# A chunk's own state as one plain fp32 matmul in place of three fp32r passes

## The diff under test

The own state becomes one plain fp32 matmul of `b_cur` (a copy of B, in two halves) and `xdec`. The splits of `xdec` (ScalarE, GpSimd) and of B (VectorE) go, with their semaphores. `xdec` has two buffers, and GpSimd waits before writing one until the own state of two units ago has been made.

```diff
-        b_hi = sb("b_hi", [P, C, P], F32R)
-        b_lo = sb("b_lo", [P, C, P], F32R)
+        b_cur = sb("b_cur", [P, C, P])
...
-        xdec = sb("xdec", [P, HH, HD])
-        xdec_hi = sb("xdec_hi", [P, HH, HD], F32R)
-        xdec_lo = sb("xdec_lo", [P, HH, HD], F32R)
+        xdec = sb("xdec", [P, 2, HH, HD])
...
                 if c < C - 1:
-                    ge(pool, s_xdlo, n)
+                    ge(pool, s_stm, n - 1 if c else n)
                     ge(pool, s_xdt, U + 1)
-                    pool.tensor_tensor(xdec[:], xdt[:], bc(2), ALU.mult).then_inc(s_xdec, 1)
+                    pool.tensor_tensor(xdec[:, u % 2], xdt[:], bc(2), ALU.mult).then_inc(s_xdec, 1)
...
-            def xdec_split(g, u):
-
-                g, u = (g + 1, 0) if u == UNITS else (g, u)
-                if u % C < C - 1:
-                    ge(pool, s_xdhi, leaves_state(g, u) + 1)
-                    pool.tensor_tensor(xdec_lo[:], xdec[:], xdec_hi[:].bitcast(F32), ALU.subtract).then_inc(s_xdlo, 1)
...
-            def xdec_split(g, u):
-
-                g, u = (g + 1, 0) if u == UNITS else (g, u)
-                if u % C < C - 1:
-                    ge(act, s_xdec, leaves_state(g, u) + 1)
-                    ge(act, s_stm, leaves_state(g, u))
-                    act.activation(xdec_hi[:], xdec[:], ACT.Copy).then_inc(s_xdhi, 1)
...
+            def take_halves(dst, src, read, n_read, written, n_written):
+
+                ge(dve, read, n_read)
+                ge(dve, written, n_written)
+                for b in range(2):
+                    cs = slice(4 * b, 4 * b + 4)
+                    dve.tensor_copy(dst[:, cs], src[:, cs]).then_inc(s_bc, 1)
...
-                        take_split(b_hi, b_lo, b_nx, 5 * g + 7, s_stm, leaves_state(g, UNITS), s_xbv, At(g, 20, 2 * (6 + 5)))
+                        take_halves(b_cur, b_nx, s_stm, leaves_state(g, UNITS), s_xbv, At(g, 20, 2 * (6 + 5)))
...
-                    ge(pe, s_xdlo, leaves_state(g, u) + 1)
+                    ge(pe, s_xdec, leaves_state(g, u) + 1)
                     ge(pe, s_st, leaves_state(g, u))
                     if u == 0:
                         ge(pe, s_bc, At(g, 5, 5))
-                    three(p_st[:].rearrange("p h d -> p (h d)"),
-                          [(w[:, c], x[:].rearrange("p h d -> p (h d)"))
-                           for w, x in ((b_hi, xdec_hi), (b_hi, xdec_lo), (b_lo, xdec_hi))],
-                          True, True).then_inc(s_stm, 1)
+                    pe.matmul(p_st[:].rearrange("p h d -> p (h d)"), b_cur[:, c],
+                              xdec[:, u % 2].rearrange("p h d -> p (h d)"), start=True, stop=True).then_inc(s_stm, 1)
```

More of the change, by code:

```diff
@@ L214, in build @@
         s_xdec = sem("s_xdec")
-        s_xdhi = sem("s_xdhi")
-        s_xdlo = sem("s_xdlo")
         s_sthi = sem("s_sthi")
@@ L672, in _ @@
             d_factor(0, 0)
-            xdec_split(0, 0)
             def body(g):
@@ L679, in body @@
                         y_lo(U - 1)
-                        if u % C == 0:
-                            xdec_split(g, u)
                     if 0 < u % C < C - 1:
@@ L690, in body @@
                         split_lo(t)
-                    if not (is_last(g) and u == UNITS - 1):
-                        if u % C < C - 1:
-                            xdec_split(g, u + 1)
                     if not now:
@@ L890, in body @@
                         from_psum(now[0], 0)
-                    if u % C == 0 and not (is_first(g) and u == 0):
-                        xdec_split(g, u)
                     if u % C == 1:
@@ L908, in body @@
                         split_hi(t)
-                    if more and u % C < C - 1:
-                        xdec_split(g, u + 1)
                     square(g, u)
@@ L1148, in _ @@
             dve.wait_ge(s_zero, 2)
-            take_split(b_hi, b_lo, b_nx, 1, s_tmt, 8, s_xbv, 2)
+            take_halves(b_cur, b_nx, s_tmt, 8, s_xbv, 2)
             take_split(c_hi, c_lo, c_nx, 3, s_tmt, 8, s_silu, 2)
```

## What the kernel has to compute

```python
decay_states = jnp.exp(A_cumsum[..., -1:] - A_cumsum)
B_decay = Bch * jnp.transpose(decay_states, (0, 2, 3, 1))[..., None]
states = jnp.einsum('bclhn,bclhp->bchpn', B_decay, xch)       # each chunk's own state
...
new_states = jnp.einsum('bhij,bjhpn->bihpn', decay_chunk, states_cat)
...
Y_off = jnp.einsum('bclhn,bchpn->bclhp', Cch, states) * state_decay[..., None]
y = (Y_diag + Y_off).reshape(Bz, L, H, P) + D_residual
...
return y @ out_proj_w.T
```

## Baseline

| | |
|---|---|
| time, median of 3 runs | 2088.66 us (2087.57 to 2090.56) |
| span of the profiled execution | 2082.1 us |
| TensorE busy | 1926.4 us, 93% |
| VectorE busy | 1463.3 us, 70% |
| GpSimd busy | 1398.8 us, 67% |
| ScalarE busy | 1368.0 us, 66% |
| GpSimd `xdec_lo`, 112 subtractions | 169.8 us busy, 133.1 us idle before them |
| granted TensorE clock, 160 to 1980 us | 0.97 to 0.98 of full speed |

### One profiled run, no edit

The page is one execution under the profiler, slowest core; times in us unless marked ns, Lnnn a source line. Parts: engine busy times, 40 slices in busy tenths (PEclk is TensorE's granted clock), DMA queues, the critical chain, the costliest instruction groups (busy, mean ns, idle before and its releaser), DMA issues.

```text
span 2082.1 us, 32217 instructions
## 1 busy us (share of the span) xinstructions
PE 1926.4 (93%) x9532; PEld 1486.9 (71%) x9532; DVE 1463.3 (70%) x1592; ACT 1368.0 (66%) x2072; POOL 1398.8 (67%) x1137
## 2 busy tenths in 40 slices
PE   7789999899989999899998999899998999989897
PEld 5667777677767777677776777677776777767675
DVE  7786776868667685776767776677766777586665
ACT  4467666677657776667766676566765767666663
POOL 4367675777658676577856867577765868667674
PEclk9899999999999999999999999999999999999998
DMA  3222122222212122122212212221221222213111
GB/s 118 94 58 78 55 68 67 65 63 56 82 54 80 59 70 67 47 73 63 81 48 87 59 53 78 64 66 53 81 57 54 86 62 60 68 55 98 46 42 66
DMA packets 133505, 139.45 MB, mean 67 GB/s; under 512 B 16849, under 2 KB 86609, under 8 KB 133300
## 3 DMA queue, kind: packets, MB, share of 16 engines
q1 hardware_dynamic: 133300, 137.03, 22.0%
HBM read 98.32 MB, written 38.67 MB: 66 GB/s over the span
## 4 chain that ended last, share of the span: by engine, by line
PE 32%; DVE 28%; issue 23%; ACT 5%; POOL 5%; DVEq 1%; ACTq 0%; POOLq 0%
PE pa L1219 14%; DVE cv L957 10%; PE p_out L1219 5%; PE p_yd L1268 4%; DVE y_sb L1003 4%; DVE m_t L986 4%; DVE y_sb L1000 2%; DVE st L1020 2%; PE p_xb L1243 2%; DVE x_tm L969 2%; PE p_yo L1219 2%; DVE wo_lo L1044 2%; PE p_yo L1295 1%; PE p_seg L1256 1%; ACT m_t L760 1%
## 5 line engine op out<-in xcount | busy, mean ns | idle before, releaser
L1219 PE MATMUL pa<-xn_hi,w_hi 128*128 128x512 f32 x1160 | 486.3, 419 | 33.3 <-issue 32.5
L1219 PE MATMUL pa<-xn_lo,w_hi 128*128 128x512 f32 x1160 | 460.8, 397 | 0.0
L1219 PE MATMUL pa<-xn_hi,w_lo 128*128 128x512 f32 x1160 | 460.5, 397 | 0.0
L957 DVE SCALAR_TENSOR_TENSOR cv<-raw,w_par,cv 128x1023 f32<-128x1023 f32 (+2 forms) x240 | 389.0, 1621 | 42.4 <-ACT cv L741 36.7
L1000 DVE TENSOR_TENSOR y_sb<-p_yo,tm 128x512 f32<-128x512 f32 x112 | 77.2, 689 | 355.5 <-issue 333.0
L566 POOL TENSOR_TENSOR w_lo<-w_raw,w_hi 128x512 fp32r<-128x512 f32 x144 | 194.4, 1350 | 186.7 <-DVE cv L957 154.3
L986 DVE TENSOR_TENSOR m_t<-m_t,g_cur 128x512 f32<-128x512 f32 x256 | 280.9, 1136 | 27.3 <-ACT m_t L768 26.3
L1219 PEld LDWEIGHTS pa<-xn_hi,w_hi 128*128 128x128 f32 x1160 | 219.9, 190 | 107.2 <-issue 61.4
L586 POOL TENSOR_TENSOR xdt<-x_tm,tm 128x512 f32<-128x512 f32 x128 | 146.4, 1143 | 181.7 <-DVE x_tm L969 92.3
L1268 PEld LDWEIGHTS p_yd<-xdt,m_t 128*128 128x128 f32 x2048 | 239.3, 192 | 35.5 <-issue 29.1
L1268 PE MATMUL p_yd<-xdt,m_t 128*128 128x64 f32 x2048 | 256.5, 279 | 4.9 <-DVE m_t L986 4.0
(11 more groups left out here) (214 smaller groups left out, 3670.0 us busy)
## 6 DMA issues: line engine op xcount, KB each, us to landing
w_raw<-w_in SPq DMA_DIRECT2D x145, 260.0 KB, 2.8
sg_d<-sg_out SPq DMA_DIRECT2D x64, 512.0 KB, 3.3
sg_in<-sg_d SPq DMA_DIRECT2D x128, 256.0 KB, 2.7
wo_raw<-w_out SPq DMA_DIRECT2D x16, 1032.0 KB, 5.3
acc<-hidden SPq DMA_DIRECT2D x4, 512.0 KB, 5.3
tm_d<-x_tm SPq DMA_DIRECT2D x1, 2048.0 KB, 7.5
seg_r<-seg_d SPq DMA_DIRECT2D x128, 6.0 KB
seg_l<-seg_d SPq DMA_DIRECT2D x128, 6.0 KB
```

The lines of the kernel that those rows point to most:

```text
L957: dve.scalar_tensor_tensor(out=cv[:, j:L], in0=raw[:, 0:L - j], scalar=w_par[:, t.slot, 3 - j:4 - j], in1=cv[:, j:L], op0=ALU.mult, op1=AL ...
L1219: ins = pe.matmul(out, a, b, start=first and i == 0, stop=last and i == n - 1)
```

## Expected

The prediction took TensorE, busy 93% of the span, to set the pace: 24 us of added work less 28 us of waits given back, 4 us faster than 2089, so 2085 us, range 2066 to 2110.

## On the chip

New time over old: 0.984, so faster.

| | before | after |
|---|---|---|
| time, median of 4 runs | 2088.84 us (2087.57 to 2090.56) | 2056.29 us (2053.04 to 2057.56) |
| ratio, with its 95% interval | | 0.984 (0.982 to 0.986) |
| span of the profiled execution | 2082.1 us | 2054.7 us |

The kernel became 1.6% faster. The page of the kernel after shows TensorE with more work than before (1935.0 us for 1926.4) in a shorter span. The three other engines have less to do: VectorE 39 us, ScalarE 59 us, GpSimd 198 us.

A forecast was written before the change was run, and what follows sets the result against it.

The forecast's parts named there:

- 24 us more TensorE work: Own state on TensorE: 112 plain matmuls at 0.17 us more plus 56 following passes at 0.09 more make 24 us.
- 28 us of waits given back: TensorE's waits for other engines: 20 us from the segment bank, 5 from the others, perhaps 3 of copy waits.
- Work taken from the other engines counts only where TensorE now waits for them: Whole kernel: TensorE sets the pace, so relief of ScalarE, GpSimd and VectorE pays only at TensorE's present waits.
- three waits of the weight loads: TensorE's waits: 38 us for the segment bank, 25 for split output weights, 21 for VectorE's copies.
- Eight VectorE subtractions: Removed VectorE work, listed among what the change takes away, with no time given.
- 71 us of ScalarE roundings and 170 of GpSimd subtractions: Removed work: 112 ScalarE roundings of 0.63 us, 71 us, and 170 us of GpSimd subtractions.
- 20 us from ScalarE's segment bank: TensorE's 38 us wait for ScalarE to empty the bank: ScalarE comes earlier, so some 20 us return.
- own other side: Segment waits come from VectorE's gate, not ScalarE's load; nothing returns, time rises to 2110; chance of slower 0.37.
- 5 us of the output weights: TensorE's waits other than the segment bank, 25 us for split output weights among them: 5 us given back.
- For the copies the sum had 3 us: TensorE's 21 us of waits for VectorE's copies: the longer matmul covers part, perhaps 3 us.
- 5 us for a dearer first pass behind it: Output projection directly after the fp32 matmul, in about half of the units: first pass 0.48 instead of 0.39 us, 56 x 0.09.
- counts almost whole: TensorE, busy 93% of the span at near full clock: its own added work lengthens the time almost fully.

The follow-up runs named there:

- run 2: The changed kernel with 28 empty semaphore instructions at the start of TensorE's program, putting its loop back at the old place: 2075.05 us, ratio 0.9944.
- run 3: The kernel before with only the plain matmul (of the two high parts); all splits still made and waited for, one buffer: 2086.05 us, ratio 0.9992.
- run 8: The kernel before with the plain matmul and two half copies instead of the split of B; splits of `xdec` stay, waited for: 2061.10 us, ratio 0.9870.
- run 7: The changed kernel with all three splits (ScalarE, GpSimd, VectorE) put back as unused work, plain matmul and two buffers kept: 2087.88 us, ratio 0.9995.

## Afterwards

### Why the prediction was wrong

The prediction was 2085 us, from 24 us more TensorE work and 28 us of waits given back. The kernel took 2056.29. The main cause is the return of the programs to the start of their loop, at which TensorE came back sooner and VectorE, without the split of B, no later; the prediction had no term for it. TensorE's pauses there fell from 32.5 to 14.4 us, and the groups came 14 us sooner through their first units. Of the 27 us between the two traces, another 12 came in units 8 and 9 of the groups, from the splits of `xdec`. Moving TensorE's loop back to its old place, in the changed kernel, cost 19 us (2075.05); putting VectorE's split of B back cost 13 (2069.12). With both splits of `xdec` put back and only that of B gone the kernel still took 2060.64, ratio 0.9876 to the kernel before; with all of them back, all of the gain was gone (2087.88). Point by point:

**Its view of TensorE's idle time was too narrow; this is the step that failed.** "Work taken from the other engines counts only where TensorE now waits for them" was costed from three waits of the weight loads. The largest wait of the matmuls, 32.5 us of `issue` (idle time for which the profile shows no releaser) ahead of the first projection at five loop returns, was in the trace before and was left out. In the weight loads' view it stood too, within a row of 60.5 us in 123 waits, the longest of 7.0 us. The edit shortens TensorE's program ahead of the loop by 28 instructions. At a return TensorE then paused 2.9 us instead of 6.5, and went on before the second transfer of the instruction queue started rather than after it; run 2, with 28 empty instructions, brought the long pause back.

**The place alone was worth nothing, for there is a second chain.** With 64 empty instructions ahead of the unchanged kernel's program, the pauses fell to 2.8 us and the time stayed (2086.78, ratio 0.9999). VectorE's first sum in a group (`y_sb`) needs a product that TensorE makes early in the group, and also VectorE, which must end the last group's tail (two small sums are its end) and then pauses for 3.2 to 3.4 us at its own loop return. Counted from the end of the last group's y transposes, the first sum came at 16.6 us before the change, and TensorE's chain ended last. With TensorE's pause short and all else as before, VectorE's did, and it came at 16.1. Only with both early does it come at 13.0 to 13.9.

The short pause itself makes VectorE's tail later, 12.9 us instead of 10.6. GpSimd's first `xdec_lo` of a group waits for a rounding on ScalarE, and ScalarE takes up the group with TensorE's first segment product. So with the long pause this subtraction starts 13.4 to 13.8 us after the transposes, behind VectorE's tail; with only the loop moved it starts at 8.3 to 10.1 us, within it. GpSimd's timeline at one return before the change:

```profile
868.55 1.28 POOL L614 TENSOR_TENSOR xdec_lo<-xdec,xdec_hi 128x512 fp32r<-128x512 f32 x1 [6.44 <-ACT xdec_hi L781]
```

And at one with only the loop moved:

```profile
1359.07 1.38 POOL L615 TENSOR_TENSOR xdec_lo<-xdec,xdec_hi 128x512 fp32r<-128x512 f32 x1 [2.69 <-ACT xdec_hi L782]
```

This is VectorE's timeline at a return before the change: TensorE's long pause leaves it waiting for a product (6.23 us), and its two small sums are quick.

```profile
861.02 2.17 DVE L1058 TENSOR_TENSOR b_lo<-b_nx,b_hi 128x1024 fp32r<-128x1024 f32 x1
...
864.97 0.16 DVE L1190 TENSOR_TENSOR sq_tot<-sq_tot,sq 128x8 f32<-128x8 f32 x1
865.17 0.17 DVE L1192 TENSOR_TENSOR sq_tot<-sq_tot,sq 128x8 f32<-128x8 f32 x1
871.56 0.69 DVE L1008 TENSOR_TENSOR y_sb<-p_yd,xd 128x512 f32<-128x512 f32 x1 [6.23 <-PE p_yd L1268]
```

The unchanged kernel with only its loop moved, at another return: the sums take 1.2 us each, and what is left ahead of the first sum is VectorE's own pause (3.17 us of `issue`).

```profile
1355.25 2.21 DVE L1059 TENSOR_TENSOR b_lo<-b_nx,b_hi 128x1024 fp32r<-128x1024 f32 x1
...
1359.24 1.23 DVE L1191 TENSOR_TENSOR sq_tot<-sq_tot,sq 128x8 f32<-128x8 f32 x1
1360.51 1.19 DVE L1193 TENSOR_TENSOR sq_tot<-sq_tot,sq 128x8 f32<-128x8 f32 x1
1364.87 0.69 DVE L1009 TENSOR_TENSOR y_sb<-p_yd,xd 128x512 f32<-128x512 f32 x1 [3.17 <-issue]
```

The changed kernel: two half copies instead of the split, and only one sum is slow. So it is at three of the five returns; at the other two the subtraction `c_lo` just ahead of the sums is (2.3 us for 1.2). The tail ends at 10.5 to 10.7 us in all five.

```profile
1092.35 2.08 DVE L1029 COPY b_cur<-b_nx 128x512 f32<-128x512 f32 x2
...
1096.20 1.24 DVE L1167 TENSOR_TENSOR sq_tot<-sq_tot,sq 128x8 f32<-128x8 f32 x1
1097.48 0.17 DVE L1169 TENSOR_TENSOR sq_tot<-sq_tot,sq 128x8 f32<-128x8 f32 x1
1101.02 0.69 DVE L977 TENSOR_TENSOR y_sb<-p_yd,xd 128x512 f32<-128x512 f32 x1 [3.38 <-issue]
```

**"Eight VectorE subtractions" had no price in the prediction's sum, and with TensorE's pause short were the dearest of what was removed.** The split of B is about 1 us longer than the two half copies (3.1 for 2.08), and lies in VectorE's tail. The lateness also carries the end of the tail, the two 8-column sums above all, into GpSimd's subtractions, where a sum takes 1.2 us instead of 0.16. With the plain matmul and the splits of `xdec` kept, taking the split of B away brought 25 us (2086.05 to 2061.10); with both splits of `xdec` put back in the changed kernel, adding it cost 27 (2060.64 to 2087.88).

**The 71 us of ScalarE roundings and 170 of GpSimd subtractions were worth 4 to 8 us.** Putting both back cost 4.4 us by the medians (2060.64), 8 by the ratios to the kernel before. They give 2.0 us in each of six groups in units 8 and 9, where the wait for the split output weight falls from 2.42 to 1.10 us and the half clock behind it goes. But without them the end of VectorE's tail meets GpSimd again at each return, and unit 3 of a group starts 0.9 us later. Which of the two splits ends the wait in unit 9 was not separated; with the subtraction alone the stretch stayed 1.2 us longer than in the changed kernel.

**The 20 us from ScalarE's segment bank did not come.** The prediction gave back 20 of the 38 us that TensorE waits for ScalarE to empty this bank. The weight loads' wait for it rose from 38.0 to 40.9 us, and the matmuls' wait stayed (22.6 and 22.4). The prediction's own other side, that these waits are not set by ScalarE's load, was right in this (that VectorE sets them was not shown); yet the time fell, for reasons outside both. The 5 us of the output weights came (25.3 to 20.0). For the copies the sum had 3 us: the weight loads' wait fell by 9.5, the matmuls' own by 1.0.

**The matmul was mis-sized a little: 18 us of work, not 24.** Start to start it is 0.86 us for 0.69 to 0.70 (112 x 0.164). The 5 us for a dearer first pass behind it, in half of the units, were wrong: an output pass follows directly in 31 of the 112, and there the pair takes 1.09 us for 0.92, no more than 0.17 above. Even these 18 us do not show in the time: with the matmul alone changed TensorE was busy 13 us longer than in the unchanged kernel with a short pause, and the two took the same time (2086.05 and 2086.78). That TensorE's own work "counts almost whole" because it is busy 93% of the span did not hold in this comparison.

### What to carry to other kernels

List every idle row of the engine that sets the pace, the `issue` rows at loop returns too, before costing a change: an edit that changes the number of instructions ahead of a loop can move these pauses (here from 2.9 to 6.5 us each, with 28 instructions), and a run with empty instructions added shows how much of a result is that. Where two engines must meet at a return, shortening one chain can show nothing until the other is short as well (here 2086.05 us in run 3 with TensorE's pause short, 2061.10 in run 8 with the split of B gone as well), so test the parts together and each taken out of the whole, not only one at a time from the start. A shorter pause on one engine can also move another engine's work into a third one's tail (here GpSimd's subtraction, from 13.4 us or more after the last transposes to 8.3 to 10.1). A small operation at the end of an engine's tail can cost what its neighbour takes (here 1.2 us instead of 0.16): look at its duration there, not at its median.

### What the runs showed of the hardware

- Return to the start of the loop over the groups: TensorE stood 2.5 to 3.2 us or 6.2 to 6.9 us, by the place of the loop alone (28 empty instructions moved it from the one to the other), and VectorE 3.15 to 3.4 us.
- VectorE's sum of 8 columns took 0.16 us alone (before, 864.97 us) and 1.2 us beside a GpSimd subtraction, ending within 0.03 us of its end (run 7, 868.49 and 869.76 us).
- A TensorE wait of 2.28 to 2.42 us in unit 9 was followed by passes at a granted clock of 0.50 (0.63 us), one of 1.10 us by passes at 1.00 (0.39 us). The length of the wait alone does not decide it: in the changed kernel three waits of 2.27 us in unit 1 (ending at 631.2, 1116.2 and 1358.2 us) were followed by a granted clock of 1.00.
- GpSimd's subtraction alone put back cost more (2074.03) than with ScalarE's rounding ahead of it (2060.64). By the trace VectorE's tail then ends 11.5 us after the last y transposes instead of 9.6, with its `c_hi` copy at 1.52 us and its first small sum at 1.25 us; no further run tested this.
